# Query jobs, output products and weight pieces reordered around the first and last attention groups

### Which function is being tuned?

```python
x = layernorm(x + ssm(x))               # x: 2 x 256 x 512
# ssm: h = dA_t * h + dBx_t; y = einsum('bdn,bn->bd', h, C_t) over 256 steps, 16 states

kv = concat([context, x], axis=1)       # 512 context rows + 256 rows of x
q, k, v = x @ Wq, kv @ Wk, kv @ Wv      # 32 query heads, 8 key/value heads, 128 wide
q, k = rms_norm(q, q_norm_w), rms_norm(k, k_norm_w)
probs = softmax(q @ k.T / sqrt(128))    # four query heads to each key/value head
x = layernorm(x + (probs @ v) @ Wo)

_, top_idx = top_k(x @ W_gate + b_gate, 2)
y_all = relu(einsum('bsd,edh->bseh', x, W_e) + b_e)
x = layernorm(x + take_along_axis(y_all, top_idx).mean(axis=2))
```

### Which lines change?

In the last group the fourth query job moves from slot 4 to slot 10 and its sums of squares from slot 5 to slot 11. Tile 0's output products of heads 0 and 1 move from behind the slots into slots 13 and 15. The pieces of the output weights are split on POOL at slots 9, 10, 10 and 12 instead of 11, 12, 14 and 15, and the remaining output products behind the slots are reordered. Before the first scores, PE makes the query products of two heads instead of three, and the third follows in slot 2. In the scan, POOL's rk_of moves ahead of the first dBx of the step. The first two bias sums of the experts move ahead of the choice of experts on DVE.

```diff
@@ -26,10 +26,14 @@
 
 LAG = 6
 WO_AT = (6, 7, 8, 9)
+WO_LAST = (13, 15)
+B_LAST = (9, 10, 10, 12)
+Q_LAST, SS_LAST = {2: 2, 10: 3}, {3: 2, 11: 3}
 Q_NEXT, Q_THIS = {10: 0, 14: 1}, {2: 2, 4: 3}
 SS_NEXT, SS_THIS = {12: 0, 15: 1}, {3: 2, 5: 3}
 A_AT, B_AT = (5, 6, 7, 8), (11, 12, 14, 15)
 A_FIRST = (3, 3, 4, 4)
+SS_FIRST = {1: 1, 3: 2, 5: 3}
 A_LD, B_LD = (9, 10, 11, 12), (0, 1, 2, 3)
 RING = 4
 NE = 8
@@ -200,7 +204,7 @@
                [PTT[:, c * SX:(c + 1) * SX] for c in range(HC)]]
         ptb = [PTT[:, 0:512], PTT[:, 512:1024]]
         xtb = [kvp[0:2], ptb, ptb, [PO[:, :], PG[:, :]]]
-        q0b = [PTT[:, 0:512], PTT[:, 512:1024], PO[:, :]]
+        q0b = [PTT[:, 0:512], PTT[:, 512:1024]]
         fbank = [PS[0][:, 0:512], PS[0][:, 512:1024], PS[1][:, 0:512], PS[1][:, 512:1024]]
 
         S = {n: sem(n) for n in (
@@ -471,10 +475,9 @@
                     k_low(j - 2)
                 if j < STEPS - 1:
                     u_of(j + 1)
-                ahead(j + 1, 0)
                 if j > 1:
                     rk_of(j - 1)
-                ahead(j + 1, 1)
+                ahead(j + 1, 0, 1)
                 pair_add(j)
                 if j == 2:
                     split(5)
@@ -497,19 +500,20 @@
                 pool.wait_ge(S["ss_read"], 4 * n[0] + h + 1)
                 pool.tensor_tensor(cq[:, h, :], ssq[:, h, :], half[:, 0:TT], ALU.pow).then_inc(S["cq_done"], 1)
 
-            for h in range(2):
-                cq_of((0, h))
+            cq_of((0, 0))
 
             def slot(g, s, ph, first=False, final=False):
-                if s in SS_THIS:
-                    cq_of((g, SS_THIS[s]))
+                this = SS_FIRST if first else SS_LAST if final else SS_THIS
+                if s in this:
+                    cq_of((g, this[s]))
                 if s in SS_NEXT and not final:
                     cq_of((g + 1, SS_NEXT[s]))
                 for c, at in enumerate(A_FIRST if first else A_AT):
                     if s == at:
                         w_piece(0, g + 1, c, (S["q_mm"], 4 * g + 4) if c == 0 else None)
-                if s in B_AT:
-                    w_piece(1, g, B_AT.index(s), (S["wo_mm"], 4 * g) if s == B_AT[0] and not first else None)
+                for c, at in enumerate(B_LAST if final else B_AT):
+                    if s == at:
+                        w_piece(1, g, c, (S["wo_mm"], 4 * g) if c == 0 and not first else None)
 
             for s in range(SLOTS):
                 slot(0, s, 0, first=True)
@@ -743,8 +747,9 @@
                 if s % 4 == 1 and not (first and s < 9):
                     o_high(n, s, (S["wo_mm"], 4 * g) if s == 9 and not first else None)
                 act.wait_ge(S["negb_done"], n + 1)
-                if s in SS_THIS:
-                    act.wait_ge(S["ss_read"], 4 * g + SS_THIS[s] + 1)
+                this = SS_FIRST if first else SS_LAST if final else SS_THIS
+                if s in this:
+                    act.wait_ge(S["ss_read"], 4 * g + this[s] + 1)
                 if s in SS_NEXT and not final:
                     act.wait_ge(S["ss_read"], 4 * g + 4 + SS_NEXT[s] + 1)
                 if not (first and s < RING):
@@ -754,13 +759,14 @@
                                bias=negb[:, s:s + 1], accum_out=lsum[:, s:s + 1]).then_inc(S["exp_done"], 1)
                 if not (first and s == 0):
                     p_high(g, s, first)
-                if s + 1 in Q_THIS and not (first and s + 1 == 2):
-                    q_evac(g, Q_THIS[s + 1])
+                job = Q_LAST if final else Q_THIS
+                if s + 1 in job:
+                    q_evac(g, job[s + 1])
                 if s + 1 in Q_NEXT and not final:
                     q_evac(g + 1, Q_NEXT[s + 1])
 
             act.wait_ge(S["kv_mm"], 4 * (CT + TT))
-            for h in range(GRP - 1):
+            for h in range(2):
                 q_evac(0, h, q0b[h], first=True)
             for s in range(SLOTS):
                 slot(0, s, 0, first=True)
@@ -1012,8 +1018,9 @@
                 dve.reduce_max(mx[:, s:s + 1], ring(ph + s)[0], AX.X).then_inc(S["mx_done"], 1)
                 if not (first and s == 0):
                     recip(n, s)
-                if s in SS_THIS:
-                    ss_evac(g, SS_THIS[s], ring(ph + s)[3])
+                this = SS_FIRST if first else SS_LAST if final else SS_THIS
+                if s in this:
+                    ss_evac(g, this[s], ring(ph + s)[3])
                 if s in SS_NEXT and not final:
                     ss_evac(g + 1, SS_NEXT[s], ring(ph + s)[3])
                 if s % 4 == 0:
@@ -1028,16 +1035,16 @@
                     p_low(n, s)
                 if s + 1 in WO_AT and not first:
                     wo_add(g - 1, WO_AT.index(s + 1))
-                if s + 1 in Q_THIS and not (first and s + 1 == 2):
-                    q_low(g, Q_THIS[s + 1])
+                job = Q_LAST if final else Q_THIS
+                if s + 1 in job:
+                    q_low(g, job[s + 1])
                 if s + 1 in Q_NEXT and not final:
                     q_low(g + 1, Q_NEXT[s + 1])
 
             dve.wait_ge(S["kv_mm"], 4 * (CT + TT))
-            for h in range(GRP - 1):
+            for h in range(2):
                 q_low(0, h, q0b[h])
-                if h:
-                    ss_evac(0, h - 1, q0b[h - 1])
+            ss_evac(0, 0, q0b[0])
             for s in range(SLOTS):
                 slot(0, s, 0, first=True)
             for g in range(1, KVH - 1):
@@ -1057,12 +1064,12 @@
                 dve.tensor_tensor(oT[1][:, 3, part], PO[:, part], oT[0][:, 3, part], ALU.subtract).then_inc(S["o_lo"], 1)
 
             o_low_half(0)
-            wo_add(KVH - 1, 0, fbank[0])
+            wo_add(KVH - 1, 0)
             wo_add(KVH - 1, 1, fbank[1])
             dve.wait_ge(S["wo_add"], 4 * KVH - 2)
             stats(2)
+            o_low_half(1)
             apply_norm(2)
-            o_low_half(1)
             xT_low(2)
             wo_add(KVH - 1, 2, fbank[2])
             wo_add(KVH - 1, 3, fbank[3])
@@ -1071,6 +1078,16 @@
             apply_norm(3)
             xT_low(3)
 
+            def bias(ep, u, t, first=False):
+                J = 8 * ep + 4 * u + t
+                dve.wait_ge(S["f_mm"], J + 1)
+                if not (first and u == 0 and t < 2):
+                    dve.wait_ge(S["relu_done"], J - 1)
+                dve.tensor_tensor(zb[t % 2], fbank[t], be_s[:, 2 * ep + u, :], ALU.add).then_inc(S["z_done"], 1)
+
+            dve.wait_ge(S["ld_be"], 16)
+            bias(0, 0, 0, first=True)
+            bias(0, 0, 1, first=True)
             dve.wait_ge(S["const_ready"], 4 + NE)
             for t in range(TT):
                 dve.wait_ge(S["lg_mm"], TT)
@@ -1092,14 +1109,6 @@
                     .then_inc(S["lg_eq"], 1)
             dve.wait_ge(S["lg_eq"], 2 * TT)
             dve.tensor_tensor(wsel[:, :, :], wsel[:, :, :], wtmp[:, :, :], ALU.add).then_inc(S["lg_w"], 1)
-            dve.wait_ge(S["ld_be"], 16)
-
-            def bias(ep, u, t, first=False):
-                J = 8 * ep + 4 * u + t
-                dve.wait_ge(S["f_mm"], J + 1)
-                if not (first and u == 0 and t < 2):
-                    dve.wait_ge(S["relu_done"], J - 1)
-                dve.tensor_tensor(zb[t % 2], fbank[t], be_s[:, 2 * ep + u, :], ALU.add).then_inc(S["z_done"], 1)
 
             def gather(J, t):
                 dve.wait_ge(S["relu_done"], J + 1)
@@ -1107,7 +1116,8 @@
 
             for u in range(2):
                 for t in range(TT):
-                    bias(0, u, t, first=True)
+                    if u or t > 1:
+                        bias(0, u, t, first=True)
                     if u or t:
                         if 4 * u + t > 4:
                             dve.wait_ge(S["acc_done"], 4 * u + t - 4)
@@ -1305,6 +1315,8 @@
                 for h in heads:
                     if t == 0 and h == 0:
                         pe.wait_ge(S["b_split"], g + 1)
+                        pe.wait_ge(S["o_lo"], 4 * g + (2 if len(heads) > 1 else 1))
+                    if t == 0 and h == 1:
                         pe.wait_ge(S["o_lo"], 4 * g + 2)
                     if t == 0 and h == 2:
                         pe.wait_ge(S["o_lo"], 4 * g + 3)
@@ -1360,33 +1372,41 @@
             def slot(g, s, ph, first=False, final=False):
                 n = SLOTS * g + s
                 if first and s == 2:
-                    pe.wait_ge(S["ss_read"], 2)
+                    pe.wait_ge(S["ss_read"], 1)
                 ss = None
-                if s in SS_THIS:
-                    ss = (g, SS_THIS[s])
+                this = SS_FIRST if first else SS_LAST if final else SS_THIS
+                if s in this:
+                    ss = (g, this[s])
                 if s in SS_NEXT and not final:
                     ss = (g + 1, SS_NEXT[s])
                 scores(g, s, n, first, ph, ss)
                 if s in WO_AT and not first:
                     t = WO_AT.index(s)
                     if t == 0:
```

(43 more changed lines are left out.)

### What does the profiler show before the change?

The page is one execution under the profiler, slowest core; times in us unless marked ns, Lnnn a source line. Parts: engine busy times, 40 slices in busy tenths (PEclk is TensorE's granted clock), DMA queues, the critical chain, the costliest instruction groups (busy, mean ns, idle before and its releaser), DMA issues.

```text
span 800.3 us, 14897 instructions
## 1 busy us (share of the span) xinstructions
PE 742.8 (93%) x5576; PEld 464.3 (58%) x5576; DVE 585.7 (73%) x969; ACT 480.5 (60%) x1082; POOL 384.0 (48%) x346
## 2 busy tenths in 40 slices
PE   5489899999998999999999999999999998889995
PEld 2155555665446666676765766766666666544442
DVE  4989799984246886776876876876877868367665
ACT  4876788765456775675775774765766757223221
POOL 2799989934205325315315324432452354057781
PEclk8699899999999999999999999999999999999998
DMA  7802621225346988697686886984985887712211
GB/s 227 363 1 53 159 79 27 28 53 132 54 111 159 145 180 159 121 177 144 139 159 126 158 170 115 177 163 92 193 162 102 171 170 143 160 53 72 93 45 52
DMA packets 246452, 101.85 MB, mean 127 GB/s; under 512 B 230048, under 2 KB 230112, under 8 KB 245488
## 3 DMA queue, kind: packets, MB, share of 16 engines
q1 hardware_dynamic: 244432, 100.76, 58.4%
q10 hardware_dynamic: 1952, 0.19, 0.2%
HBM read 43.18 MB, written 1.11 MB: 55 GB/s over the span
## 4 chain that ended last, share of the span: by engine, by line
PE 40%; DVE 20%; ACT 7%; issue 3%; DMA 1%; POOL 0%; POOLq 0%; DVEq 0%; ACTq 0%
PE SR L1462 9%; PE POG L1314 9%; DVE mx L1012 7%; PE POG L1355 6%; PE POG L1291 5%; DVE RA L992 4%; PE SR L1329 4%; DVE RB L992 2%; DVE negb L1023 2%; PE SR L1334 2%; PE SR L1300 2%; ACT RB L753 2%; ACT RA L725 2%; DVE RA L981 2%; ACT RA L722 1%
## 5 line engine op out<-in xcount | busy, mean ns | idle before, releaser
L753 ACT ACTIVATE RB<-SR,negb,cq 128x768 f32<-128x768 f32 x128 | 126.7, 990 | 132.4 <-DVE negb L1023 130.5
L498 POOL TENSOR_TENSOR cq<-ssq,half 128x4 f32<-128x4 f32 x32 | 33.2, 1038 | 228.9 <-DVE ssq L986 228.9
L435 POOL TENSOR_TENSOR RB<-RB 128x512 f16<-128x512 f32 x96 | 136.7, 1424 | 8.0
L1012 DVE TENSOR_REDUCE mx<-SR 128x1 f32<-128x768 f32 x128 | 121.4, 948 | 0.0
L1355 PE MATMUL POG<-RA,RB 128*128 128x128 f16 x768 | 106.0, 220 | 0.0
L1329 PE MATMUL SR<-kTc,RA 128*128 128x512 f16 x384 | 104.4, 381 | 0.9 <-ACT RB L753 0.9
L1355 PE MATMUL POG<-RA,Vc_hi 128*128 128x128 f16 x1024 | 92.9, 220 | 7.0 <-DMA RA<-RB 3.0
L433 POOL TENSOR_SCALAR RB<-RB 128x512 f16<-128x512 f32 x96 | 65.2, 679 | 53.5 <-PE POG L1314 39.4
L1355 PEld LDWEIGHTS POG<-RA,Vc_hi 128*128 128x128 f16 x1024 | 72.7, 98 | 24.9 <-issue 7.4
L1462 PE MATMUL SR<-RB 128*128 128x512 f16 x384 | 83.5, 379 | 2.8 <-DVE RB L927 1.7
L1291 PE MATMUL POG<-RB 128*128 128x512 f16 x360 | 82.6, 379 | 0.0
(11 more groups left out here) (147 smaller groups left out, 1311.9 us busy)
## 6 DMA issues: line engine op xcount, KB each, us to landing
RB<-wa SPq DMA_DIRECT2D x48, 256.0 KB, 3.8
RB<-wb SPq DMA_DIRECT2D x48, 256.0 KB, 3.7
RB<-scratch SPq DMA_DIRECT2D x16, 512.0 KB, 5.7
kTc<-pieces SPq DMA_DIRECT2D x4, 1024.0 KB, 8.8
RA<-be SPq DMA_DIRECT2D x1, 2048.0 KB, 7.6
RB<-xT SPq DMA_DIRECT2D x4, 256.0 KB, 3.9
Vc_hi<-pieces SPq DMA_DIRECT2D x1, 1024.0 KB, 18.0
RB<-pieces SPq DMA_DIRECT2D x1, 1024.0 KB, 19.9
```

The costliest lines, as they stand in the source:

```text
L435: last = pool.tensor_tensor(w[1][:, c, :], f[:, c, :], w[0][:, c, :], ALU.subtract)
L753: act.activation(Pb[s % RING], ring(ph + s)[0], ACT.Exp, scale=cq[:, h, t:t + 1], bias=negb[:, s:s + 1], accum_out=lsum[:, s:s + 1]).then_ ...
L1012: dve.reduce_max(mx[:, s:s + 1], ring(ph + s)[0], AX.X).then_inc(S["mx_done"], 1)
```

### How fast was the old version?

| | before |
|---|---|
| median of three runs | 803.73 us |
| lowest, highest | 801.36, 804.61 us |
| profiled execution, its own time | 802.14 us |
| profiled execution, its span | 800.3 us |
| PE busy | 742.8 us (93%) |
| DVE busy | 585.7 us (73%) |
| ACT busy | 480.5 us (60%) |
| POOL busy | 384.0 us (48%) |
| mean granted PE clock | 0.975 |

### Did it help?

The edit cost 0.69% of the run time.

The kernel after the change takes 808.86 us (median of seven runs, 806.36 to 809.70) against 803.73 us before: the ratio is 1.0069, with a 95% interval of 1.0050 to 1.0088. It is slower, by about 5.5 us by that ratio and 5.1 us by the medians. The profiled execution took 809.59 us, with a span of 807.8 us, and is one of the slower of the seven runs, so the two profiled spans differ by more, 7.5 us.

The account below looks back on a forecast made before the run. PE was taken to set the pace almost everywhere (93% busy), so gains lie where PE waits. The terms -4 + 0.5 - 1 - 3.2 - 1.1 gave -8.8 us, about 795 us; predicted 795.5 us, range 790 to 801.5.

Parts of the forecast that it names:

- -1 us for the last group: Last group: about 3.5 us of PE leaves a PE-bound stretch, a DVE bubble of about 3 us appears, pieces clear DVE: -1 us.
- The bubble of the query job: Last group's DVE-bound slots: the moved query job holds DVE until ACT has evacuated it, a bubble of about 3 us.
- The expected 1 us from pieces out of DVE's way: Last slots of the last group: POOL's pieces no longer in DVE's way; with this the group was counted at -1 us.
- Rk ahead of dBx: Scan: rk nearly 4 us sooner fills POOL's idle time and cuts PE's 8.6 us of waits for k_high and k_full: -4 us.
- The start: Before the first scores: scores and exponential about 3 us earlier, but head 2's job in slot 2 gives it back: +0.5 us.
- The tail: Behind the slots: waits for o_low and the transposed half go, -3.2 us; early bias sums take L1102's wait, -1.1 us.
- strongest way to the other side: Two query jobs each cost 3 us more than freed, scan gains nothing, tail gains 4.3 us: +1.7 us, 805.5 us; no own chance.

### Why was the prediction wrong?

**Main cause: a job was moved without asking who waits for it.** The prediction counted -1 us for the last group: 3.5 us of PE freed by moving the fourth query job from slot 4 to slot 10, a bubble of about 3 us on DVE there, and POOL's pieces out of DVE's way. This is the step that failed. It left out that POOL's first piece of the next weights waits for that very job, as it overwrites the weights that the job reads. POOL works its list in order, and behind those pieces stand the output pieces, which the change had set earlier, and cq of the fourth head. POOL idled 23.66 us, until the job ended. DVE then waited 6.54 us for cq and, in the same time, PE waited 10.04 us for the output pieces, and the stretch from slot 9's output product to slot 15's scores in the last group grew from 16.6 to 29.7 us. With only the query job put back into slot 4, the kernel took 798.7 us, 0.52% under the time before, and PE's wait of 10 us was gone; with the job left in slot 10 and the pieces of the next weights set behind the output pieces and cq, it took 801.4 us, and that wait was 0.69 us. The job's move alone, on the kernel before, cost 0.34%.

**The bubble of the query job: right.** The prediction said that a query job among slots bound by DVE holds DVE for about 3 us. DVE's maximum of slot 10 came 3.36 us later with the pieces out of the way, against about 3.4 us freed earlier: even without the stall the move gains nothing. It costs something further on, which the prediction did not count: DVE was late behind the slots as well, PE waited 2.62 us for it and then ran for 3.6 us at a granted clock of 0.53, so that with the pieces set behind the stretch from slot 15 to the experts took 24.5 us, and with the job back in slot 4 21.7 us. The expected 1 us from pieces out of DVE's way had the pieces of the expert in the wrong place: with the job in slot 10 they come after it, into the last slots. There DVE's subtraction took 1.45 us and once 1.96 us instead of 1.01 us while POOL split a piece.

The Trainium skill, "Advanced Engine Details and Errata", section GPSIMD Details, says that POOL shares a read and a write interface with DVE and conflicts with DVE instructions that have two inputs in SBUF. The trace agrees: DVE's subtraction has two such inputs and took 1.45 us beside POOL's split, 1.01 us without it.

**Rk ahead of dBx, counted as -4 us: wrong.** Rk is POOL's inverse roots for the keys' norm; ACT needs them to write the keys that PE waits for (k_full). The step that failed is that rk was what these waits hung on. It did come nearly 5 us earlier in one step. But ACT then waited 3.33 and 3.70 us for the transposing DMA that empties its buffers, and POOL idled 5.34 us for ACT's squares. PE's wait for k_full was 10.5 us instead of 8.6 us, and the last scan started 1.1 us later than before. Alone, this part measured a ratio of 1.0013, with an interval of 0.9996 to 1.0031 that holds no change but not the 4 us. In that run's profile ACT waited 5.8 us for the transposing DMA instead of 9.1, and PE's wait was 5.4 us: the gain of rk ahead comes and goes with that DMA.

**The start, counted as +0.5 us: right in mechanism.** The first exponential moved ahead by 3.3 us against the last scan, and head 2's job in slot 2 took it back, with 3.40 us of idle time on DVE. By slot 6 of the first group the balance was -0.6 us (its exponential starts 88.01 us after the last scan instead of 88.58). This part was read from the profiles and not run alone.

**The tail, counted as -3.2 and -1.1 us: right, where nothing else delays DVE.** PE's waits of 1.5 us for o_low and 1.1 us for the bias sums went, and that of 1.7 us for the transposed half fell to 0.5 us. From the scores of slot 15 to the first expert product the kernel took 21.2 us instead of 24.8, and 21.7 us with the query job back in slot 4; with the job in slot 10 and the pieces set behind, DVE's lateness left 24.5 us. With the job back, the stretch from the experts' start to the end took 87.45 us instead of 88.31, 0.9 us less, which fits the early bias sums. The tail was not run alone. In the profiled execution of the whole change this last gain was hidden: with the granted clock at 0.76 from 717 to 724 us, one expert product took 4.44 us instead of 2.75.

The spans' sum: +1.1 for the scan, -4.0 from there to slot 9 of the last group, +13.1 up to slot 15, -3.6 up to the experts and +0.8 behind, together +7.4 of the 7.5 us between the two spans. The timed medians are 5.1 us apart. The prediction's strongest way to the other side, +1.7 us, had it right that the scan gains nothing, but the stall that PE and DVE met behind POOL's list was not in it.

### What carries over to other kernels?

Before a job is moved later, list every wait on its semaphore, and then what stands behind each of those waits in the waiting engine's list. A POOL with 47% busy time held up PE by 10 us here, when one gated piece headed its list. A wait in the profile tells who came last, not what would come next: before pricing an earlier operand, read when the next gate of the same consumer opens, here the DMA that empties its buffer.

### What did the runs show of the hardware?

After the 10 us of idle time PE came back at half its clock. The windows of the kernel after (length, PE, PEld, DVE, ACT and POOL busy with counts, granted clock, DMA share, GB/s):

```profile
672.00:683.00 11.00, 0.96 (x13) 0.57 (x10) 4.06 (x8) 3.52 (x8) 10.22 (x10) 0.70 0.42 88
683.00:687.00 4.00, 4.00 (x23) 2.37 (x22) 2.57 (x4) 1.83 (x4) 0.00 (x0) 0.54 1.00 193
...
717.00:724.00 7.00, 7.00 (x34) 3.90 (x34) 1.82 (x12) 0.65 (x2) 2.63 (x3) 0.76 0.41 136
```

From 683 to 687 us the granted clock was 0.54, which is the level of 1.2 GHz for nearly all of it, and the scores' three products took 1.48 us instead of 0.81. So a stall of PE can cost more than its length. Shorter waits were followed by the same level: after 2.62 us, with the pieces set behind, the clock was 0.53 for 3.6 us; after 4.87 us, with the job's move alone, it was 0.53 from 680 to 685 us. The length of the wait alone does not tell: after one of 1.94 us at the same place the kernel before kept 1.00 (670 to 680 us), while the kernel with rk_of moved alone fell to 0.76 (676 to 680 us) and its scores took 1.49 us. The second fall, from 717 us on, came without such a gap, and what brought it stays open; the kernel with rk_of moved alone, whose experts are those of before, shows it too (0.72 from 708 to 714 us).

Four profiles with the same scan code, rk ahead, started the last scan at 169.84, 169.89, 172.89 and 173.16 us. This is a spread of 3.3 us in one stage, as large as most terms of the sum. It goes with ACT's waits for the transposing DMA of the keys, which were 4.2 and 5.8 us in all in the two early ones and 9.1 and 10.8 us in the two late ones. The three profiles with rk behind dBx lie between, at 170.86 to 171.80 us. Whether the spread of the timed runs comes from this is not shown.
